# First expert layer of a two-layer GNN with experts: one fixed home per weight, a ring of twelve raw pieces, tokens gathered by lists

### What does this kernel compute?

```python
# E = 8 experts, H = 1024, K = 2 experts per token, D = 512, 1024 tokens
scores = xf @ router_w + router_b
probs = softmax(scores)
topk_p, topk_i = top_k(probs, K)
gates = zeros(T, E); gates[t, topk_i] = topk_p
h = einsum('td,edh->teh', xf, w1) + b1
gated = silu(einsum('teh,ehf->tef', h, wg) + bg) * (einsum('teh,ehf->tef', h, wv) + bv)
y = einsum('tef,efd->ted', gated, w2) + b2
out = einsum('ted,te->td', y, gates)
```

### What was edited?

Each weight of an expert gets one fixed place for its halves (W1, WG, WV, W2) instead of three rotating areas. The third area becomes a ring of twelve raw pieces, loaded in pairs of 1 MB; X stays where it is and is neither saved nor restored. W1, WG and WV of the next expert are split in the last slot of the expert before it, and W2 in the expert's own first slot. TensorE runs one loop over all slots with no branches in it, and one last slot without the hidden product of a slot behind it; before the value product it waits for VectorE to have ended the slot before. Tokens are no longer scattered to DRAM: VectorE and TensorE make a list of tokens for every slot, and GpSimd gathers the rows of a slot by an indirect DMA. Ahead of the layer some splits of the first expert move, and the whole of WV of the first expert is split before the first slot.

```diff
-        AREAS = (UP0, DOWN, UP1)
+        W1_HOME, WG_HOME, WV_HOME, W2_HOME = UP0, UP0 + W1P, DOWN, DOWN + WVP
+        RAW = U[:, place(UP1):place(UP1) + 2 * PAIRS * PIECE]
+        def raw_piece(c):
+            at = c % (2 * PAIRS)
+            return RAW[:, at * PIECE:(at + 1) * PIECE]
+        def home(c):
+            return (W2_HOME + c if c in W2C else W1_HOME + c - W1C[0] if c in W1C else
+                    WG_HOME + c - WGC[0] if c in WGC else WV_HOME + c - WVC[0])
...
+        def slot_lists(own):
+            choices = dest[:, :, :].rearrange("p a i -> p (a i)")
+            own(nc.vector.tensor_tensor(slot_ge, spread(choices, P, CHOICES, SLOTS0), over_tiles(slot_lo, P, CHOICES, SLOTS0),
+                                        ALU.is_ge))
+            own(nc.vector.tensor_reduce(slot_of, slot_ge, AX, ALU.add))
+            nc.vector.tensor_tensor(slot_hot, spread(slot_of, P, CHOICES, SLOTS0), over_tiles(slot_no, P, CHOICES, SLOTS0),
+                                    ALU.is_equal)
+            own(nc.vector.tensor_scalar(place_in, slot_of, -float(P), float(P + 1), ALU.mult, ALU.add))
+            own(nc.vector.tensor_tensor(place_in, place_in, choices, ALU.add))
+            for k in range(2):
+                for i in range(NT):
+                    c = k * NT + i
+                    last = nc.vector.tensor_scalar(place_hot[:, c, :], rank_up[:, :], place_in[:, c:c + 1],
+                                                   tok_f[:, i:i + 1], ALU.is_equal, ALU.mult)
+            last.then_inc(list_hots, 1)
...
+        def load_pair(eng, k, w2_of, others_of):
+            c = 2 * k
+            e, w, rows, first = ((w2_of, w2, 2 * P, c) if c in W2C else (others_of, w1, P, c - W1C[0]) if c in W1C else
+                                 (others_of, wg, P, c - WGC[0]) if c in WGC else (others_of, wv, P, c - WVC[0]))
+            part = w[ds(e, 1), first * rows:(first + 2) * rows, :].rearrange("a (k p) c -> p (a k) c", p=P)
+            at = c % (2 * PAIRS) * PIECE
+            to = RAW[:, at:at + 2 * PIECE].rearrange("p (k c) -> p k c", k=2 * rows // P)
+            eng.dma_start(to, part).then_inc(ring_in[k % PAIRS], 16)
...
+        def landed(eng, cycle, k):
+            eng.wait_ge(ring_in[k % PAIRS], cycle * 32 + 16 * (1 + (k >= PAIRS) + (k % PAIRS >= 2)))
+        def high_of(act, cycle, pieces):
+            for c in pieces:
+                landed(act, cycle, c // 2)
+                split_high(raw_piece(c), home(c))
+        def low_of(dve, cycle, pieces):
+            for c in pieces:
+                dve.wait_ge(hi_done, cycle * EP + (SPLIT0 + c + 1))
+                split_low(raw_piece(c), home(c))
...
+                def load_pairs(cycle, w2_of, others_of, pairs):
+                    for k in pairs:
+                        sp.wait_ge(lo_done, cycle * EP + (SPLIT0 + 2 * (k - PAIRS) + 2))
                         sp.sem_inc(all_stored, 1)
-                        load_piece(sp, e if i < DOWNP else following, i)
-                sp.wait_ge(first_ready, 1)
-                sp.dma_start(b2_bc, row_bc(b2[0], D)).then_inc(b2_in, 16)
-                load_pieces(0, 0, None, range(RING - 1, DOWNP))
-                sp.wait_ge(r0.plan_ready, 1)
-                load_pieces(0, None, expert_at(sp, word_of(sp, 1)), range(DOWNP, EP))
-                def next_bias(place, word):
-                    done = nc.s_assert_within(field_of(sp, word, 16, 31, 0, SLOTS0 - 3), 1, SLOTS0 - 3,
+                        load_pair(sp, k, w2_of, others_of)
...
-                scatter(pool, r0, slots0_x, 2, XN0)
-                with pool.Fori(1, total + 1) as s:
+                pool.wait_ge(lists_ready, 1)
+                with pool.Fori(1, total) as s:
                     pool.wait_ge(xtr_ps, s)
-                    pool.dma_start(x_slot, slots0_x[ds(s * P, P), :]).then_inc(xg_in, 16)
+                    nc.gpsimd.tensor_copy(first_tok[:, 0:1], slot_tok[:, ds(s, 1)]).then_inc(tok_here, 1)
+                    pool.wait_ge(tok_here, s)
+                    pool.sem_inc(all_stored, 1)
+                    nc.gpsimd.indirect_dma_start(x_slot, None, xn_d, bass.IndirectOffsetOnAxis(first_tok[:, 0:1], 0)
+                                                 ).then_inc(xg_in, 16)
...
+                low_of_first_up(NT - 1)
+                low_of_first_up(NT)
...
                 order_tables(own, first_list)
+                low_of_first_up(NT + 1)
+                low_of_first_up(NT + 2)
                 low_of_x(0)
                 plan_tables(own)
-                for i in range(NT - 1, UPP):
-                    low_of_first_up(i)
+                low_of_first_up(NT + 3)
+                dve.wait_ge(zeros_out, 16)
+                dve.wait_ge(ranks_ready, 2)
+                slot_lists(own)
+                dve.wait_ge(bias_sb, 3)
+                biases_of(0)
+                dve.wait_ge(bias_here, 1)
+                hidden_whole(0)
+                low_of_hidden(0)
+                dve.wait_ge(list_ps, 1)
+                nc.vector.tensor_copy(slot_tok, PS[:, 5, 32:32 + SLOTS0]).then_inc(lists_ready, 1)
+                low_of(dve, -1, WVC)
+                dve.wait_ge(lo_done, SPLIT0)
                 dve.sem_inc(y_sb, 1)
-                dve.wait_ge(bias_sb, 3)
-                biases_of(0, 0)
-                dve.wait_ge(bias_here, 1)
-                hidden_whole(0, 0)
-                low_of_hidden(0)
                 dve.wait_ge(r0.plan_ready, 1)
...
+                def expert(cycle, final):
+                    word = word_of(dve, cycle)
+                    n, base = slots_of(dve, word)
+                    e = following(dve, word)
+                    last = dve.snap(n - 1)
                     with dve.Fori(0, n) as j:
                         s = base + j
-                        def split(when, place, phase, pieces):
-                            with dve.If(j == when):
-                                low_of_pieces(dve, place, phase, pieces)
-                        split(late, e, phase, range(EARLY[2][1]))
                         with dve.If(j < 1):
-                            low_of_pieces(dve, e, phase, range(EARLY[2][1], DOWNP))
-                        for g in range(3):
-                            split(times[g], e, phase, UP_GROUPS[g])
-                        split(early, e + 1, phase + 1, range(*EARLY[0]))
-                        gated_half(phase, s, 0)
-                        low_of_x(s + 1)
+                            low_of(dve, cycle, W2C)
+                        if not final:
+                            with dve.If(j == last):
+                                low_of(dve, cycle, W1C)
+                                low_of(dve, cycle, WGC[:4])
+                            low_of_x(s + 1)
+                        else:
+                            with dve.If(j < last):
+                                low_of_x(s + 1)
+                        gated_half(s, 0)
                         low_of_gated(s, 0)
-                        split(third, e, phase, UP_GROUPS[2])
-                        split(early, e + 1, phase + 1, range(*EARLY[1]))
-                        gated_half(phase, s, 1)
+                        gated_half(s, 1)
                         low_of_gated(s, 1)
-                        with dve.If(j == times[3]):
-                            dve.wait_ge(bias_here, e + 2)
-                            hidden_whole((phase + 1) % 3, s + 1)
-                        with dve.If(j < times[3]):
-                            hidden_whole(phase, s + 1)
-                        low_of_hidden(s + 1)
-                        split(early, e + 1, phase + 1, range(*EARLY[2]))
+                        if not final:
+                            with dve.If(j == last):
+                                biases_of(e)
+                                dve.wait_ge(bias_here, cycle + 2)
+                                low_of(dve, cycle, WGC[4:6])
+                            hidden_whole(s + 1)
+                            with dve.If(j == last):
+                                low_of(dve, cycle, WGC[6:])
+                            low_of_hidden(s + 1)
+                            with dve.If(j == last):
+                                low_of(dve, cycle, WVC)
+                        else:
+                            with dve.If(j < last):
+                                hidden_whole(s + 1)
+                                low_of_hidden(s + 1)
                         dve.wait_ge(y_ps, s + 1)
...
-                def expert(e, phase):
-                    up, down = up_area(phase), down_area(phase)
-                    n, base, (_, _, _, last_slot) = plan_of(pe, e)
-                    with pe.Fori(0, n) as j:
-                        s = base + j
-                        pe.wait_ge(hT_ready, s * 2 + 2)
-                        pe.wait_ge(lo_done, e * EP + UPP)
-                        gate_or_value(up + W1P, 2, g_ps, P)
-                        pe.wait_ge(lo_done, e * EP + (UPP + WVP))
```

(120 more changed lines are left out.)

208 lines of the change are left out of this document (84 added, 124 removed).

### What does the profiler show before the change?

How to read it: one execution, slowest core, us unless ns; L and a number is a source line. 1 busy time by engine, 2 the same in 40 slices (tenths; PEclk the granted TensorE clock), 3 DMA queues, 4 the chain that set the end, 5 groups by cost and what they waited for, 6 DMA issues and landing times. The chain is left out here.

```text
span 1213.4 us, 31526 instructions
## 1 busy us (share of the span) xinstructions
PE 1028.3 (85%) x11954; PEld 800.3 (66%) x11973; DVE 653.4 (54%) x1291; ACT 396.5 (33%) x622; POOL 86.9 (7%) x131
## 2 busy tenths in 40 slices
PE   4699894688999999998899989999894499818991
PEld 2244353677999999997799878998883234613440
DVE  6998677867332222375736865377614924432334
ACT  1243343654331111363535653255513410101110
POOL 2000013300000000000000000000004100021002
PEclk9799896899999999999999989999997599758996
DMA  9820163967220000165725854167543300581225
GB/s 322 312 116 35 53 213 120 331 228 284 80 86 17 17 17 17 54 238 194 282 86 190 298 193 182 69 237 293 199 150 108 118 1 1 187 297 61 94 96 173
DMA packets 79074, 183.58 MB, mean 151 GB/s; under 512 B 7632, under 2 KB 26768, under 8 KB 78864
## 3 DMA queue, kind: packets, MB, share of 16 engines
q1 hardware_dynamic: 68672, 152.86, 35.3%
q0 software_dynamic: 7440, 24.39, 6.1%
q10 hardware_dynamic: 2880, 5.24, 1.1%
HBM read 145.76 MB, written 38.80 MB: 152 GB/s over the span
## 5 line engine op out<-in xcount | busy, mean ns | idle before, releaser
L1106 PE MATMUL PS<-R,U 128*128 128x128 f16 x9696 | 567.7, 222 | 34.4 <-DVE U L483 16.6
L1106 PEld LDWEIGHTS PS<-R,U 128*128 128x128 f16 x9696 | 562.9, 100 | 41.3 <-issue 22.6
L483 DVE SCALAR_TENSOR_TENSOR U<-X,U 128x1024 f16<-128x1024 f32 x92 | 107.2, 1222 | 44.8 <-ACT U L479 44.4
L835 DVE SCALAR_TENSOR_TENSOR R<-PS,R 128x128 f32<-128x128 f32 x160 | 45.0, 345 | 129.8 <-PE PS L1106 128.6
L479 ACT ACTIVATE U<-X 128x1024 f16<-128x1024 f32 x92 | 91.6, 1055 | 60.8 <-DVE R L840 39.4
L1106 PE MATMUL PS<-U,R 128*128 128x512 f16 x480 | 108.2, 382 | 3.5 <-issue 3.5
L1285 ACT ACTIVATE R<-PS,R 128x128 f32<-128x128 f32 x160 | 45.4, 367 | 143.6 <-PE PS L1106 143.6
L483 DVE SCALAR_TENSOR_TENSOR U<-R,U 128x1024 f16<-128x1024 f32 x66 | 77.2, 1221 | 25.0 <-ACT U L479 24.9
L1014 PE MATMUL PS<-U,R 128*128 x298 | 76.2, 410 | 15.3 <-DVE U L766 13.4
L1106 PEld LDWEIGHTS PS<-U,R 128*128 128x128 f16 x480 | 46.4, 98 | 56.8 <-issue 5.7
L766 DVE TENSOR_SCALAR U<-R 128x1024 f16 x156 | 75.3, 483 | 0.1
(11 more groups left out here) (309 smaller groups left out, 878.5 us busy)
## 6 DMA issues: line engine op xcount, KB each, us to landing
X<-in_L_ffn_wv_dram SPq DMA_DIRECT2D x32, 512.0 KB, 5.6
X<-in_L_ffn_w_dram SPq DMA_DIRECT2D x32, 512.0 KB, 5.4
X<-in_L_ffn_wg_dram SPq DMA_DIRECT2D x28, 512.0 KB, 7.9
R<-in_L_ffn_wv_dram SPq DMA_DIRECT2D x24, 512.0 KB, 5.5
U<-in_L_ffn_W_dram SPq DMA_DIRECT2D x24, 512.0 KB, 9.5
R<-in_L_ffn_w_dram SPq DMA_DIRECT2D x21, 512.0 KB, 5.6
R<-in_L_ffn_wg_dram SPq DMA_DIRECT2D x21, 512.0 KB, 8.6
R<-slots_x POOLq DMA_DIRECT2D x36, 256.0 KB, 3.0
```

The costliest lines, as they stand in the source:

```text
L483: nc.vector.scalar_tensor_tensor(half(block, 1, range(PIECE)), piece, W_UP, half(block, 0, range(PIECE)), ALU.mult, ALU.subtract).then_inc ...
L835: last = nc.vector.scalar_tensor_tensor(gated[:, f, :], PS[:, 4 + h, f % 4 * P:(f % 4 + 1) * P], bias_now[:, q, 2, f:f + 1], gated[:, f, : ...
L1106: last = nc.tensor.matmul(out, left(a), right(b), start=(start and n == 0 and a + b == 0), stop=(stop and n == len(pairs) - 1 and a == 1))
```

### How long did it take before?

| | |
|---|---|
| median of 3 runs | 1213.73 us (1210.74 to 1219.27) |
| the profiled execution | 1215.04 us, span 1213.4 us |
| mean granted TensorE clock | 0.914 of full speed |
| busy: TensorE | 1028.3 us (85%) |
| busy: VectorE | 653.4 us (54%) |
| busy: ScalarE | 396.5 us (33%) |
| HBM read / written | 145.76 MB / 38.80 MB |
| line 1106 (all expert-layer products), idle of TensorE before it | 34.4 us before the 128-column form, 3.5 us before the 512-column form |

### Faster or slower?

Change in run time: -2.6%.

The changed kernel takes 1182.90 us (median of four runs, 1179.80 to 1186.51), against 1213.49 us before: 30.6 us less, a ratio of 0.974 with an interval of 0.970 to 0.979. The forecast was 1192 us, with a range from 1179 to 1209.

The account below looks back on a forecast made before the run. TensorE was taken as the limit in the middle of the layer. Gains of 12 us (start), 4 (single-slot pairs) and 5.4 (last hidden product), about 21 us, gave 1192 us, between 1179 and 1209.

Parts of the forecast that it names:

- The middle of the layer: Seven slots in a row, 32.4 us each on TensorE with nothing idle between them; the change can't touch them.
- The last hidden product: Behind the last slot: a third of 288 matmuls in 16.24 us goes away, a gain of 5.4 us.
- the first gate starts 2 us sooner: Start of the layer: the first gate can begin 2 us earlier, part of the 12 us that come back there.
- The scatters, the save of X and its return: Token scatters and the saving and return of X: said to be off the path, with no term in the sum.
- all of the first two slots' loss: Slots 0 and 1: 18.9 us over two full-speed slots, TensorE waiting for VectorE's splits; to fall to about 8 us.
- Around single-slot experts: Three pairs of slots: loss per pair 10.5 us instead of about 12, a gain of only 4 us in all.
- the hidden product waits for VectorE: In a single-slot expert VectorE has all 24 pieces, some 37 us, holding up the hidden product by about 5 us.
- the 2 to 3 us at the next gate: After a single-slot expert: the next gate held up by 2 to 3 us, within the 8 us put on each pair.
- VectorE's jump into new code: At each of three pairs: 2.5 us for VectorE's jump into the next expert's code, on top of 8 us.

### Why the forecast came out right, and where it was too small

The kernel went from 1213.5 to 1182.9 us, 30.6 us less; the forecast was 1192 us, 21.5 less, with a range from 1179 to 1209. The direction was right and the time inside the range, but two of its steps were wrong.

**The main cause of the gain** is that TensorE waits less at the start of the layer and around the three later experts of a single slot, and runs the same matmuls there at a higher granted clock. Of the 33.0 us between the two profiled spans, 16.6 are idle time of TensorE, 11.8 the same matmuls in less busy time, and 5.6 the hidden product behind the last slot, which is gone; small differences ahead of and behind the layer make up the rest. The idle time that went has two names in the trace: 12.5 us in which TensorE waited for nothing that the profile shows ("issue"), and 4.45 us for the second slot's tokens. The wait for splits, which the forecast was about, did not shrink in sum: 16.6 us before, 16.7 after. It moved from the value product (13.5 us before, none after) to the hidden product of the single-slot experts (15.3 us after).

A trace names only what ended a wait last. What the parts of the change are worth in the changed kernel was tried by undoing them one at a time:

- The sixteen scatters of tokens no longer stand before the tokens of the second slot. With sixteen scatters put back in that place, the kernel took 1192.1 us, 9.2 more (11.2 from the first gate to the last), and the first two slots took 80.5 us instead of 69.4 (83.7 before the change).
- WV is split in the last slot of the expert before it. Split in the first slot of its own expert, the kernel took 1192.7 us, 9.8 more; the value product then waited seven times, 16.3 us in all.
- TensorE's loop is one copy of code. With five copies and two branches the kernel took 1189.8 us, 6.9 more; with the branches in one copy 1184.5, only 1.6 more.
- The ring has twelve pieces. With eight the kernel took 1189.2 us, 6.3 more.

The hidden product behind the last slot was not tried alone; by the traces the last slot took 32.8 us before the change and ends some 5.6 us sooner after it.

**Step by step.**

*The middle of the layer is bound by TensorE and can't change.* Right: seven slots in a row take 226.95 us before and 226.96 after.

*The last hidden product is worth 5.4 us, and the first gate starts 2 us sooner.* About 5.6, and only 0.6. From the first tokens on TensorE to the first gate it took 14.7 us instead of 17.7, but those tokens came 2.4 us later. Since they came anywhere between 198.2 and 202.3 us in the runs with parts undone, single profiles don't tell why.

*The scatters, the save of X and its return are off the path.* Wrong for the scatters, which the forecast put at nothing without a reason. In the steady slots GpSimd does have some 30 us to spare (632 us idle ahead of its 20 loads, by the page before). But the scatters are issued once, just when the second slot's tokens are wanted, and the load of those tokens stood behind them on the same engine. The row of the wait was in the trace: TensorE was idle for 4.45 us until those tokens had landed, at 239.4 us. The forecast had put all of the first two slots' loss down to splits. Their gain was forecast as about 11 us (18.9 us of loss going down to 8; with the 2 us of the earlier gate that makes 12.9, and the sum has 12) and came out as 14.3; the size was nearly right, but the reason was half wrong, and that the sizes agree is in part luck. The save of X and its return were not tried alone; nothing came back behind the layer, and 0.6 us ahead of it.

*Around single-slot experts (the one slot and the slot behind it) the loss over two full-speed slots only goes from about 12 to 10.5 us, a gain of 4 us in all.* Wrong; this is the term that was mis-sized, with 14.1 us measured. The three pairs of slots took 77.3, 76.5 and 75.4 us before and 71.9, 71.6 and 71.6 after, where two slots at full speed take 64.8; so the loss is 6.7 to 7.0 us a pair after the change and not 10.5. One wait was as forecast: the hidden product waits for VectorE, which has W2, W1 and half of WG to split first, 5.0 to 5.3 us by the trace, 5 forecast. But the 2 to 3 us at the next gate, and 2.5 us for VectorE's jump into new code, did not come; the gate follows the down projection at once.

On the side of the kernel before, the forecast took it for granted that all of the loss was splits. In the three pairs splits were only 10.1 of 22.6 us of TensorE's idle time; the other 12.5 us were put down to "issue" and were overlooked. The wait for splits even grew there, to 15.3 us, and the issue waits went. The run with five copies of TensorE's loop as the only difference shows where a part of them came from: it took 6.9 us more, with 5.9 us of issue waits, and the queue that loads instructions in blocks of 16 KB had 51 loads, as before the change, against 19 in the changed kernel. In the changed kernel no block is loaded between 254 and 857 us, and no wait of TensorE in the layer is put down to issue. That all 12.5 us were such loads is not shown: of the 5.9 us only 3.9 are in the pairs (6.5 of 8.7 us where WV was split late as well).

The Trainium skill, in "Runtime: NRT & Kernel Launch", section "Instruction fetch mechanics", says that a taken branch whose target isn't in the current window of two pages makes the engine fetch the target's page before it goes on. The trace of the kernel before agrees in where the blocks come: 38 of its 51 loads fall in the first two slots and the three pairs, where experts change, and none between 300 and 527 us, in seven slots of one expert. By the same section a page is 16 KiB or 256 instructions, and there the trace differs: each of those seven slots ran 508 matmuls and as many weight loads, about twice what two such pages hold, and the loop went back to its start without a load. The 2048 instructions that the section gives TensorE's memory would hold a slot.

*The granted clock* was left out of the sum. In the two traces less idle time went with less busy time: the clock, 1.00 of its upper level (2.4 GHz) in the undisturbed slots, was 0.90 in the mean over the first two slots before the change and 0.96 after, and 0.93 to 0.96 in the pairs against 0.98. TensorE had stood idle before the slower matmuls: the 96 of the hidden product behind 5.27 us of idle time took 6.83 us, where 96 in an undisturbed stretch took 5.52. In all, the same matmuls took 11.8 us less busy time, beside 16.6 us less idle time. The length of the waits alone does not fix the clock: with the branches in one copy the three hidden products waited 5.0 to 5.3 us as well, and the pairs ran at 0.95 and took 2.3 us more in all. That the total came out near the forecast is partly luck: the pairs gave 10 us more than forecast, through waits and a clock that were not in the sum.

**What stays open.** The parts undone alone don't add up to the gain: the four runs cost 32.2 us, and with the last hidden product some 37.8, more than the 30.6 us gained. Five copies and a late split of WV do add up (16.3 us together, first gate to last gate 18.4 against 6.3 + 11.5), and bring the three pairs back to 229.6 us, where the kernel before took 229.1. But with late WV, five copies, the ring of eight, the scatters and a spare hidden product all at once the kernel took 1234.5 us, 20.5 more than the kernel before; by the traces 19.0 of that are in the three pairs. That kernel still has fixed homes, where the kernel before had three areas that rotate and could split pieces of the next expert ahead. This suggests that with a ring of eight fixed homes by themselves are a loss, and that the deep ring and the early WV pay for them; it agrees with ScalarE's waits for raw pieces, 41.0 us in that run, 1.7 with five copies and late WV alone, and 6.8 in the changed kernel. It was not shown: the rotating areas were not tried with the other parts of the change, and that run also fetches tokens by lists. How much of the 9.2 us that the scatters cost in the changed kernel the kernel before really lost is not known either; TensorE's wait for those tokens was 4.45 us there and 12.07 in the run.

### What carries over to other kernels?

Idle time of the limiting engine that is put down to "issue" is a term of the sum like any other: look whether its instruction blocks are loaded at the same places, and whether fewer copies of the loop would stay at hand. An engine that is idle for most of the span can still hold up the start of a stage, if a burst of its work stands in the queue ahead of the one transfer that the stage waits for; read the first slots by themselves, not from the steady ones. And several parts of a change that each hide a wait need not be additive: undo them singly and together before one of them is called the cause.

### What did the runs show of the hardware that was not expected?

- TensorE ran 18 slots of a loop of more than 500 matmuls each without one load of an instruction block; with five copies of such a loop there were 32 loads more (51 against 19) and two waits of 2.0 and 3.9 us for which the profile shows no releaser.
- A gather of 128 token rows by GpSimd behind sixteen scatters reached TensorE 9.6 us after GpSimd began to copy its list (234.04 to 243.63 us), and that copy began only 7.57 us after the last scatter was issued, when they had landed.
